# Value products of an attention step in two halves of the query columns, one behind each pair of heads

## The edit

The value products of a step are divided by query columns, 256 and 256. The first half is issued behind the first pair of heads, the second half behind the second pair; only the second one counts up `pv_done`. ScalarE's copies of bank 6 move from the first to the second half of their steps.

```diff
-            def values(i, s):
+            def values(i, s, half):
                 g, t = s // T % G, s % T
-                pe.wait_ge(m["st_exp"], (i * STEPS + s) * 2 + 2)
-                if t == 0 and not (at_first(i) and s == 0):
-                    pe.wait_ge(m["ov_ready"], i * G + s // T)
+                cols_of = slice(half * (S // 2), (half + 1) * (S // 2))
+                if half == 0:
+                    pe.wait_ge(m["st_exp"], (i * STEPS + s) * 2 + 2)
+                    if t == 0 and not (at_first(i) and s == 0):
+                        pe.wait_ge(m["ov_ready"], i * G + s // T)
                 for hh in range(GH):
                     n = 2 * s + hh // 2
-                    last = pe.matmul(bank[6][32 * hh:32 * hh + 32, :], va[:, t, g * GH + hh, :],
-                                     eb[:, n % EBUFS, (hh % 2) * S:(hh % 2 + 1) * S], start=t == 0, stop=t == T - 1,
+                    e_cols = slice(hh % 2 * S + half * (S // 2), hh % 2 * S + (half + 1) * (S // 2))
+                    last = pe.matmul(bank[6][32 * hh:32 * hh + 32, cols_of], va[:, t, g * GH + hh, :],
+                                     eb[:, n % EBUFS, e_cols], start=t == 0 and half == 0, stop=t == T - 1 and half == 1,
                                      tile_position=(0, 32 * hh))
-                last.then_inc(m["pv_done"], 1)
+                if half:
+                    last.then_inc(m["pv_done"], 1)
...
-                    if half == 0 and (s >= 1 or finish):
-                        values(i, s - 1)
+                    if s >= 1 or finish:
+                        values(i, s - 1, half)
...
-            values(B - 1, STEPS - 1)
+            values(B - 1, STEPS - 1, 0)
+            values(B - 1, STEPS - 1, 1)
...
-                if at == (0, 0):
+                if at == (0, 1):
                     sums_out(b, G - 1)
...
-                    if at in ((4, 0), (8, 0), (12, 0)):
+                    if at in ((4, 1), (8, 1), (12, 1)):
                         sums_out(i, s // T - 1)
...
-            finish_at(B - 1, (0, 0))
+            finish_at(B - 1, (0, 1))
```

## The computation

```python
energy = jnp.einsum('nhqd,nhkd->nhqk', q, k)
attention = jax.nn.softmax(energy / jnp.sqrt(jnp.float32(hd)), axis=-1)
out = jnp.einsum('nhqk,nhkd->nhqd', attention, v)
out = out.transpose(0, 2, 1, 3).reshape(N, S, H * hd)
out = jnp.einsum('nsd,ed->nse', out, fc_w) + fc_b
```

## Where the time went without the edit

| | before |
|---|---|
| time, median of 3 | 1164.17 us (1162.01 to 1165.1) |
| profiled execution: time, span | 1166.73 us, 1164.5 us |
| TensorE matmul busy | 947.2 us (81%) |
| VectorE busy | 786.6 us (68%) |
| ScalarE busy | 554.9 us (48%) |
| GpSimd busy | 589.0 us (51%) |
| value products (L1483) | 136.4 us, 1024 records, 605 ns each |
| scores (L1450) | 233.2 us, 512 records, 460 ns each |
| keys as rows (L1469) | 200.9 us, 512 records, 398 ns each |
| row maxima (L652) | 164.4 us and 164.5 us, 512 records in all |

### One profiled run, no edit

How to read it: one execution, slowest core, us unless ns; L and a number is a source line. 1 busy time by engine, 2 the same in 40 slices (tenths; PEclk the granted TensorE clock), 3 DMA queues, 4 the chain that set the end, 5 groups by cost and what they waited for, 6 DMA issues and landing times.

```text
span 1164.5 us, 17220 instructions
## 1 busy us (share of the span) xinstructions
PE 947.2 (81%) x4992; PEld 591.2 (51%) x4992; DVE 786.6 (68%) x1995; ACT 554.9 (48%) x769; POOL 589.0 (51%) x686
## 2 busy tenths in 40 slices
PE   4555564589999699999999999989999988999960
PEld 2333333377777255455555445445455445777750
DVE  5999999946455376787777877776767744543542
ACT  3222222145444147666666666656666664544420
POOL 3577776614065533655756748437184412215455
PEclk9677766689999679999999999999999998999995
DMA  8960001013243000000000000001000001224342
GB/s 315 404 259 18 19 18 42 22 49 108 77 108 87 22 1 1 19 1 19 19 1 22 16 19 19 1 4 44 1 19 1 19 1 46 80 85 110 103 129 76
DMA packets 76293, 69.98 MB, mean 60 GB/s; under 512 B 9008, under 2 KB 61616, under 8 KB 75824
## 3 DMA queue, kind: packets, MB, share of 16 engines
q1 hardware_dynamic: 67152, 51.50, 13.5%
q0 software_dynamic: 8192, 16.79, 5.0%
q10 hardware_dynamic: 864, 0.60, 0.2%
HBM read 26.92 MB, written 41.94 MB: 59 GB/s over the span
## 4 chain that ended last, share of the span: by engine, by line
PE 51%; DVE 21%; POOL 15%; issue 9%; ACT 1%; DMA 1%; SPq 1%; POOLq 0%; DVEq 0%; ACTq 0%
PE banks L1450 8%; PE banks L1483 7%; PE banks L1469 6%; PE banks L1396 5%; POOL xs L1040 4%; PE banks L1384 4%; PE banks L1372 3%; DVE mpad_odd L652 3%; PE banks L1374 3%; PE banks L1373 3%; PE banks L1203 3%; DVE attn L522 2%; POOL ybuf L1057 2%; PE banks L1440 2%; POOL room L1143 2%
## 5 line engine op out<-in xcount | busy, mean ns | idle before, releaser
L905 ACT ACTIVATE wstage<-banks 128x1024 f32<-128x1024 f32 x256 | 261.9, 1025 | 172.6 <-PE banks L1469 168.8
L1450 PE MATMUL banks<-room 128*128 128x512 f32 x512 | 233.2, 460 | 22.5 <-DVE mpad_odd L652 15.8
L652 DVE TENSOR_REDUCE mpad_even<-banks 128x1 fp32r<-128x512 f32 x256 | 164.4, 684 | 59.2 <-PE banks L1450 56.0
L1469 PE MATMUL banks<-qpm,room 128*128 128x512 f32 x512 | 200.9, 398 | 0.0
L1143 POOL TENSOR_TENSOR room<-krow,cols 128x512 fp32r<-128x512 f32 x128 | 129.6, 1044 | 124.7 <-ACT krow L895 124.7
L652 DVE TENSOR_REDUCE mpad_odd<-banks 128x1 fp32r<-128x512 f32 x256 | 164.5, 683 | 37.8 <-PE banks L1450 34.6
L1057 POOL DMA_INDIRECT ybuf<-ys,yslots x128 | 122.1, 954 | 118.3 <-DMA ys<-yrow 54.3
L1040 POOL DMA_INDIRECT xs<-xn_ff,slots x128 | 126.5, 988 | 87.0 <-DVE slots L425 54.9
L1450 PEld LDWEIGHTS banks<-room 128*128 128x128 f32 x512 | 99.6, 194 | 116.7 <-DVE mpad_odd L652 42.8
L1483 PE MATMUL banks<-wstage 128*32 128x512 f32 x1024 | 136.4, 605 | 4.4 <-ACT wstage L905 4.4
L621 DVE TENSOR_TENSOR prod<-banks,gel 128x512 f32<-128x512 f32 x84 | 57.9, 689 | 106.7 <-ACT gel L868 105.9
(11 more groups left out here) (173 smaller groups left out, 1499.1 us busy)
## 6 DMA issues: line engine op xcount, KB each, us to landing
xs<-yrow SPq DMA_DIRECT2D x9, 2048.0 KB, 14.2
xin<-xs SPq DMA_DIRECT2D x168, 64.0 KB
ys<-yrow SPq DMA_DIRECT2D x42, 256.0 KB, 2.2
res<-in_x SPq DMA_DIRECT2D x8, 256.0 KB, 5.8
wstage<-in_wgate SPq DMA_DIRECT2D x1, 2048.0 KB, 10.1
xs<-xn_ff,slots POOLq DMA_INDIRECT x128
ybuf<-ys,yslots POOLq DMA_INDIRECT x128
out<-res SPq DMA_DIRECT2D x8, 256.0 KB, 3.8
```

Source lines behind the costliest of these rows:

```text
L652: dve.tensor_reduce(mpad[group % 2][:, at % T, hh, ONE:ONE + 1], bank[hh % 2][:, :], AX.X, ALU.max, negate=True).then_inc(m["sc_max"], 1)
L905: act_e.activation(eb[:, n % EBUFS, :], banks[:, two:two + 2, :].rearrange("p a s -> p (a s)"), ACT.Exp, scale=SCALE_B).then_inc(m["st_exp ...
L1450: pe.matmul(bank[hh % 2][:, :], qp[:, g, t * P:(t + 1) * P], kp[:, hh, g, :], start=True, stop=True).then_inc(m["sc_ps"], 1)
L1469: last = pe.matmul(bank[KEY_BANKS[pair] + hh % 2][:, :], kp[:, hh, g, t * P:(t + 1) * P], qpm[:, g % 2, :], start=True, stop=True)
```

## Expected

The prediction took the heads stage as bound by TensorE's instruction order: 1164 us plus 35 for second blocks, less 15 for filled waits and 6 for hidden restart costs, gives 1178 us, range 1157 to 1198 us.

## On the chip

Change in run time: +0.65%.

| | before | changed |
|---|---|---|
| median (runs on the same chip) | 1164.37 us (7 runs, 1162.01 to 1169.13) | 1172.25 us (7 runs, 1170.86 to 1174.35) |
| span of the profiled execution | 1164.5 us | 1170.0 us |
| first to last block of value products | 423.29 to 966.30 us | 423.23 to 974.18 us |

The ratio is 1.0065, with a 95% interval of 1.0048 to 1.0082: slower by about 8 us. The heads stage alone is longer by 7.9 us (550.95 against 543.01 us between its first and last value block), so the difference arises where the change acts; the 423 us ahead of it are the same. In these two executions the spans differ by only 5.5 us, as the stretch behind the heads stage was 2.4 us shorter in the changed one; executions of one kernel scatter by as much. The stage ends near 967 us in the kernel before, and not at about 950 us.

The account below looks back on a forecast made before the run.

Parts of the forecast that it names:

- The order of TensorE sets the end of the stage: Heads stage: bound by TensorE's own instruction order, with outright waits for VectorE's maxima only 12.8 us in 400 us.
- The price: Second value block per step on TensorE: entering, leaving and starting it cost about 0.27 us a step, 35 us in 128 steps.
- The borders: Around a value block: entry from the last keys and exit from score to keys each cost 0.1 us over the usual distance.
- The start inside a block: Within the value block: about 0.07 us of its 0.99 us is starting the products, 0.92 us is streaming.
- What comes back: Heads stage: about 15 us back from the 18 us of waits for maxima and shorter waits, plus 6 us of restart costs.
- restart costs: At the added value blocks: some of these costs vanish in waits that stay, say 6 us.
- That maxima are what the second block fills: Pair of heads without a value block: it gets one, so VectorE's two maxima are covered in both halves, about 15 us back.
- The copies half a step later should fit behind the next pair's scores: ScalarE's copies of the sums: moved half a step later, they should be hidden by the next pair's scores; no cost counted.
- The other side: Heads stage: restart hides under running products and all waits for maxima go, 1164 - 18 = 1146 us; chance of faster 0.22.

## Afterwards

### Why the prediction was right in direction and size, and where its terms were off

The main cause of the slower time: a second block of narrow value products in a step costs TensorE 0.33 us, by estimate 42 us over 127 steps, and what it fills is worth, by difference, only about 34 us. The kernel became 8 us slower. With both halves issued together behind the first pair, so divided but with one block, the kernel took the time of before (ratio 1.0005, interval 0.9992 to 1.0019): the crossing costs, not the division.

- **The order of TensorE sets the end of the stage: held.** The stage grew by 7.9 us from first to last value block, and steps that make row maxima in their second half grew by the whole 0.33 us (from 3.73 to 4.06 us), with no wait to soften it.
- **The price, forecast as 0.27 us a step and 35 us: mechanism right, size too small.** The borders were as read, 0.1 us each. The start inside a block was put at 0.07 us, since a row of full-array products gave 0.92 us of streaming for the block; half a block less is 1.00 - 0.57 = 0.43 us less, so the block streams for 0.85 us, and 0.14 us is paid by each block. At both borders the trace shows the weights loaded only with their own product, where within a run of scores and keys they load one product ahead. The Trainium skill, TensorEngine Tiling (Array Packing), section Tiling Modes, Key Properties, says that a change of the tiling mode, not of the tile alone, makes TensorE drain. The trace agrees for the way in, 0.32 us from the keys into a block against 0.24 us into fp32 products of the full array; no run here separates the drain from the late load. The way out cannot be put down to the tiles: the second product behind full-array transposes is as late (0.32 us) as behind a block (0.33 us).
- **What comes back, forecast as 15 us of waits for maxima and 6 us of restart costs hidden in other waits: also too small, 34 us.** That count went by the waits for maxima in the steps whose second half is empty. By steps, what came back is 0.33 us less the change of the step. The four of the 16 steps of a batch that held nothing but scores and keys in their second half gave back 0.75, 0.49, 0.48 and 0.39 us, 2.1 us a batch or, by estimate, 15 us in seven batches, as much as the forecast had for all waits for maxima. Step 7 and the pair of steps 8 and 9, which place queries and keys, gave another 0.60 and 0.51 us, 8 us in seven batches by the same estimate; TensorE's waits for GpSimd's split fell from 7.7 to 4.3 us. The last batch, which has no scores of a following one, was left out of the forecast: it fell from 60.31 to 57.77 us though it paid for its blocks too. Waits of the value products for exponentials fell from 4.4 to 0.5 us over the stage.
- **That maxima are what the second block fills: only in part.** With the maxima over a quarter of the keys (290 in place of 684 ns each) the undivided kernel took 1141.60 us and the divided one 1157.93 us. The distance grew from 8 to 16 us and not to 42: in the undivided kernel waits for exponentials (4.4 to 7.0 us) and for GpSimd (7.7 to 11.1 us) grew as those for maxima fell.
- **The copies half a step later should fit behind the next pair's scores: true only beside a second block.** In the changed kernel one wait of 0.5 us is left. In the undivided kernel the same move cost 7 us (ratio 1.0059), with 18 waits for the copy. That the two like losses, ratios 1.0059 and 1.0065, have different causes is shown by the waits: value products that wait for a copy start late by 6.5 us in all with the late copies alone, by 0.6 us in the changed kernel and by 0.7 us in the kernel before. With the products split in the last step of each group alone, and late copies, the kernel was 5 us slower, with the same 0.6 us.
- **The other side, 1146 us with restarts hidden and all waits gone: did not come.** The steps with row maxima in their second half and no wait to fill kept 0.31 to 0.33 us of the price.

Two errors of 7 and 13 us with opposite signs left the sum 6 us above the measured time (1178 against 1172.25 us). That the size came so near is luck in part: the error in what comes back, 13 us, is larger than the whole loss of 8 us, and the error in the price made up for half of it.

### What to carry to other kernels

Dividing a block of column-tiled products cost nothing measurable here as long as its parts stayed together; each further crossing from full-array products and back cost 0.33 us. Such a block is worth splitting only where the half that receives it had TensorE waiting for longer than that: compare the steps one by one, and batch by batch, since here six of sixteen became shorter and three paid nearly in full in every batch. And when one part of a change alone reproduces its whole loss, look for that part's wait in the changed kernel's trace before giving it the blame.

### What the runs showed of the hardware

Sixteen fp32 records of 256 columns in four column tiles held TensorE for 1.00 us, as long as eight of 512; yet eight of 256 between full-array products hold it for 0.57 us, not 0.50. The loss so sits at the crossings and not in the number of records, which doubled at no measurable cost. Of the crossing, the slow way in (0.32 us from the last keys) belongs to the column tiles, as full-array fp32 products start 0.24 us behind the keys; the slow way out (0.33 us to the second product) does not, as it is 0.31 to 0.32 us behind full-array fp32 transposes and products too.
